# Post-norm layer of gated linear attention and a seven-product FFN: x1 sums ahead of tile 2's statistics, loads spread over the first FFN product, another order of partial products in the last pair

## What was changed

It has three parts. (1) In the first pair VectorE makes the sums of x1 between the additions of tile 2's projection, after i = 0, 2, 3 and 5, and takes tile 2's statistics in blocks 4 to 7 of the first FFN product. (2) In the SyncE queue the four ring loads go one to a block (0 to 3), the stores of the pair before one to a block (4 to 11), the loads of x for tile `b + 2` behind the blocks, and those for tile `a + 2` between the ring loads 5 to 8. (3) In the last pair the order of products is m3, m5, m7, m1, m2, m4, m6 in place of m3, m5, m7, m1, m6, m2, m4; m6 takes the preloaded weights and its own banks, tile `a` is complete with m4, and the final norms and stores go tile by tile in place of alternating.

```diff
+def order(p):
+    return ("m3", "m5", "m7", "m1", "m6", "m2", "m4") if p + 1 < NP else ("m3", "m5", "m7", "m1", "m2", "m4", "m6")
...
         def product_bank(p, m, j):
-            return bk(p, (6 if m in ("m3", "m7", "m6") else 2) + j)
+            i = order(p).index(m)
+            return bk(p, (6 if i % 2 == 0 and (i < 6 or p + 1 == NP) else 2) + j)
...
                 for o in range(13):
                     load_fc(p, o + 3)
-                    if o == 0:
-                        for m in range(4):
-                            load_ring(p, m)
-                    if p >= 1 and o in (5, 7, 9, 11):
-                        j = (o - 5) // 2
-                        store_y(a - 2, j)
-                        store_y(b - 2, j)
-                    if p + 1 < NP and o in (6, 8, 10, 12):
-                        j = (o - 6) // 2
-                        if j >= 1:
-                            if p >= 1:
-                                load_x(a + 2, j - 1)
-                            load_x(b + 2, j - 1)
+                    if o < 4:
+                        load_ring(p, o)
+                    if p >= 1 and 4 <= o < 12:
+                        store_y(a - 2 + o % 2, (o - 4) // 2)
                 if p + 1 < NP:
-                    if p >= 1:
-                        load_x(a + 2, 3)
-                    load_x(b + 2, 3)
+                    for j in range(4):
+                        load_x(b + 2, j)
...
                 for m in range(4, 28 if p + 1 < NP else 24):
                     load_ring(p, m)
+                    if 1 <= p < NP - 1 and 5 <= m < 9:
+                        load_x(a + 2, m - 5)
...
-            for j in range(4):
-                for t in (NT - 2, NT - 1):
-                    rstd(8 * (NP - 1) + 2 * j + t % 2 + 1, lc2(t, j), "ve_a2", "gp_v2", "gp_nr", "gp_r2")
+            for t in (NT - 2, NT - 1):
+                for j in range(4):
+                    rstd(8 * (NP - 1) + 4 * (t % 2) + j + 1, lc2(t, j), "ve_a2", "gp_v2", "gp_nr", "gp_r2")
...
                         wo_out(t, i)
-                        if i % 2 == 1:
+                        if i % 2 == 1 and t != 2:
                             stats1(t, i // 2)
-                        if (t, i) in ((2, 1), (b, 5)) and (t, p) != (1, 0):
+                        if p >= 1 and (t, i) == (b, 5):
                             x1_sums(p, 0)
-                        if t == 2 and i in (3, 5, 7):
-                            x1_sums(p, i // 2)
+                        if t == 2 and i in (0, 2, 3, 5):
+                            x1_sums(p, (0, 2, 3, 5).index(i))
...
+                    if p == 0 and 4 <= o < 8:
+                        stats1(2, o - 4)
...
-            for j in range(4):
-                stats2(NP - 1, j)
+            p, a, b = NP - 1, NT - 2, NT - 1
+            for j in range(4):
+                add_in(p, "m4", j)
+                for ab in range(2):
+                    e.wait_ge(s["ve_pj"], add_number(p, "m4", j, ab))
+                    if ab:
+                        e.wait_ge(s["ac_y"], 8 * (p - 1) + 2 * j + ab + 1)
+                    bn("ve_b2", lc2(a + ab, j), xr[(a + ab) % 4][:, j * 1024:(j + 1) * 1024], 0)
+                e.wait_ge(s["ve_b2"], 16 * p + 4 + 2 * j + 1)
+                e.bn_aggr(out=lnc[:, lc2(a, j) + 12:lc2(a, j) + 14],
+                          in_=lnc[:, lc2(a, j):lc2(a, j) + 12]).then_inc(s["ve_a2"], 1)
+            for j in range(4):
+                add_in(p, "m6", j)
+                e.wait_ge(s["ve_pj"], add_number(p, "m6", j, 0))
+                bn("ve_b2", lc2(b, j), xr[b % 4][:, j * 1024:(j + 1) * 1024], 1)
+                e.wait_ge(s["ve_b2"], 16 * p + 12 + j + 1)
+                e.bn_aggr(out=lnc[:, lc2(b, j) + 12:lc2(b, j) + 14],
+                          in_=lnc[:, lc2(b, j):lc2(b, j) + 12]).then_inc(s["ve_a2"], 1)
```

More of the change, by code:

```diff
@@ L170 @@
 NP = NT // 2
-PRODUCTS = ("m3", "m5", "m7", "m1", "m6", "m2", "m4")
 FC_PLACE = {"p1": 0, "p2": 1, "p3": 2, "p5": 3, "p7": 4, "p6": 5, "p4": 6}
@@ L177, with add_number, last_add @@
 SUMS = {"m5": 0, "m7": 16, "m1": 32, "m6": 48, "m2": 64}
[L180 to L190, removed]
+def order(p):
+    return ("m3", "m5", "m7", "m1", "m6", "m2", "m4") if p + 1 < NP else ("m3", "m5", "m7", "m1", "m2", "m4", "m6")
+def add_number(p, m, j, i):
+    ps = order(p)
+    return 48 * p + 4 * sum(len(ADDS[o]) for o in ps[:ps.index(m)]) + j * len(ADDS[m]) + i + 1
+def last_add(p, m, j, i):
     ab, dh, _ = ADDS[m][i]
-    out = 0
-    for o in PRODUCTS[:PRODUCTS.index(m)]:
+    ps, out = order(p), 0
+    for o in ps[:ps.index(m)]:
         for n, (ab2, dh2, _) in enumerate(ADDS[o]):
             if (ab2, dh2) == (ab, dh):
-                out = add_number(o, j, n)
+                out = add_number(p, o, j, n)
     return out
@@ L416, in load_ring @@
                     e.wait_ge(s["pe_kb"], 112 * p + 4 * (m - 3))
-                a = PLACE[PRODUCTS[m // 4]] * 8192 + m % 4 * 2048
+                a = PLACE[order(p)[m // 4]] * 8192 + m % 4 * 2048
                 e.dma_start(out=ring[m % 4], in_=wpj_s[:, a:a + 2048]).then_inc(s["pr%d" % (m % 4)], 16)
@@ L426, in store_y @@
                 if dh is None:
-                    e.wait_ge(s["ac_y"], 8 * (t // 2) + 2 * j + 1 + t % 2)
+                    e.wait_ge(s["ac_y"], 8 * (t // 2) + (2 * j + t % 2 if t < NT - 2 else 4 * (t % 2) + j) + 1)
                 e.dma_start(out=yv[:, 4 * t + j, c0:c1_], in_=xr[t % 4][:, j * 1024 + c0:j * 1024 + c1_]
@@ L528, in _ @@
                     load_fc(p, o + 3)
-                    if o == 0:
-                        for m in range(4):
-                            load_ring(p, m)
-                    if p >= 1 and o in (5, 7, 9, 11):
-                        j = (o - 5) // 2
-                        store_y(a - 2, j)
-                        store_y(b - 2, j)
-                    if p + 1 < NP and o in (6, 8, 10, 12):
-                        j = (o - 6) // 2
-                        if j >= 1:
-                            if p >= 1:
-                                load_x(a + 2, j - 1)
-                            load_x(b + 2, j - 1)
-                    if p + 1 == NP and o == 12:
-                        for j in range(4):
[L544 to L548, removed]
-                if p + 1 < NP:
-                    if p >= 1:
-                        load_x(a + 2, 3)
-                    load_x(b + 2, 3)
+                    if o < 4:
+                        load_ring(p, o)
+                    if p >= 1 and 4 <= o < 12:
+                        store_y(a - 2 + o % 2, (o - 4) // 2)
+                if p + 1 < NP:
+                    for j in range(4):
+                        load_x(b + 2, j)
+                else:
+                    for j in range(4):
+                        e.wait_ge(s["ys_0%d" % j], 16 * 3)
+                    for i in range(2):
+                        a4 = PLACE["m6"] * 8192 + i * 4096
+                        e.dma_start(out=wpl[:, i * 4096:(i + 1) * 4096], in_=wpj_s[:, a4:a4 + 4096]
+                                    ).then_inc(s["wpl"], 16)
                 for m in range(4, 28 if p + 1 < NP else 24):
                     load_ring(p, m)
+                    if 1 <= p < NP - 1 and 5 <= m < 9:
+                        load_x(a + 2, m - 5)
                     if p + 1 < NP:
@@ L566, in _ @@
             a, b = NT - 2, NT - 1
-            for j in range(4):
-                store_y(a, j)
-                if j < 3:
-                    store_y(b, j)
+            for j in range(7):
+                store_y(a + j // 4, j % 4)
             for dh in range(2):
@@ L936, in out_proj @@
                     elif t > 0:
-                        e.wait_ge(s["ve_pj"], 48 * (p - 1) + add_number("m6", i, 0))
+                        e.wait_ge(s["ve_pj"], add_number(p - 1, "m6", i, 0))
                     elif i < 2:
@@ L979, in fc_first @@
                 elif o == 1 and p >= 1:
-                    e.wait_ge(s["ve_pj"], 48 * (p - 1) + add_number("m4", 1, 1))
+                    e.wait_ge(s["ve_pj"], add_number(p - 1, "m4", 1, 1))
                 elif o == 1:
@@ L1011, in bank_free @@
                     if j < 2 and p >= 1:
-                        e.wait_ge(s["ve_pj"], 48 * (p - 1) + add_number("m4", 2 + j, 1))
+                        e.wait_ge(s["ve_pj"], add_number(p - 1, "m4", 2 + j, 1))
                     elif j < 2:
@@ L1022, in bank_free @@
                 else:
-                    before_it = {"m7": "m3", "m1": "m5", "m6": "m7", "m2": "m1", "m4": "m2"}[m]
-                    e.wait_ge(s["ve_pj"], 48 * p + add_number(before_it, j, len(ADDS[before_it]) - 1))
+                    i = order(p).index(m)
+                    before_it = order(p)[5 if i == 6 and p + 1 < NP else i - 2]
+                    e.wait_ge(s["ve_pj"], add_number(p, before_it, j, len(ADDS[before_it]) - 1))
             def product(p, m, js):
-                i = PRODUCTS.index(m)
-                last = m == "m4" and p + 1 == NP
+                i = order(p).index(m)
```

(42 more changed lines are left out.)

## The computation

```python
# attention: q, k, v, g, gk from x; gated linear attention in chunks; o -> RMS norm * silu(g)
x = _layernorm(x + o.reshape(B, L, DV) @ Wo)                 # x1; L 2048, width 1024, DV 2048
h = x @ fake_quant(W_fc).T + b_fc + 2 * (x @ A_fc.T) @ B_fc.T      # 1024 -> 4096
h = gelu(h, exact)
h = h @ fake_quant(W_proj).T + b_proj + 2 * (h @ A_proj.T) @ B_proj.T   # 4096 -> 1024
y = _layernorm(x + h)
```

## The kernel as it stood

| what | value |
| --- | --- |
| median of 3 runs | 1954.7 us (1953.51 to 2004.38) |
| the profiled execution: time, span | 1951.83 us, 1949.4 us (core 3) |
| spans of the 8 cores | 1934.0 to 1949.4 us |
| TensorE busy | 1892.0 us, 97% |
| VectorE, ScalarE, GpSimd busy | 65%, 45%, 33% |
| HBM traffic | 173 GB/s over the span |
| landing of a first-product load (896 KB) | 6.6 us median |
| landing of a ring load (512 KB) | 4.7 us median |
| highest slice of the DMA's rate | 272 GB/s |

### One profiled run, no edit

How to read it: one execution, slowest core, us unless ns; L and a number is a source line. 1 busy time by engine, 2 the same in 40 slices (tenths; PEclk the granted TensorE clock), 3 DMA queues, 4 the chain that set the end, 5 groups by cost and what they waited for, 6 DMA issues and landing times.

```text
span 1949.4 us, 35065 instructions; the slowest of 8 cores (1934.0 to 1949.4 us)
## 1 busy us (share of the span) xinstructions
PE 1892.0 (97%) x9279; PEld 855.1 (44%) x9279; DVE 1261.8 (65%) x2212; ACT 885.5 (45%) x1398; POOL 640.0 (33%) x883
## 2 busy tenths in 40 slices
PE   7999999999999999999999999999999999999997
PEld 3444444444444444444434444444444444444443
DVE  2567777778877777765455584756556566465584
ACT  3566765667676667652225500472013730127402
POOL 3323222225445554543290000290012810026401
PEclk9999999999999999999999999999999999999999
DMA  9956563548755564669935488385963759726653
GB/s 156 174 164 171 170 194 108 147 141 234 216 174 166 169 171 136 171 173 221 211 100 177 142 204 245 126 267 172 272 148 117 231 196 243 203 52 217 197 160 119
DMA packets 211308, 343.79 MB, mean 176 GB/s; under 512 B 113216, under 2 KB 148288, under 8 KB 208896
## 3 DMA queue, kind: packets, MB, share of 16 engines
q1 hardware_dynamic: 207216, 320.16, 56.8%
q0 software_dynamic: 3904, 21.40, 6.7%
HBM read 270.36 MB, written 67.11 MB: 173 GB/s over the span
## 4 chain that ended last, share of the span: by engine, by line
PE 82%; DMA 7%; issue 3%; DVE 2%; SPq 2%; POOL 2%; ACT 1%; DVEq 0%; ACTq 0%; POOLq 0%
PE r L745 11%; PE r L865 10%; PE r L1050 9%; PE r L841 9%; PE r L956 9%; PE o L1050 5%; PE o L956 4%; PE r L947 4%; DMA wts<-wfc_s 3%; PE psc L1050 2%; PE pt L1050 2%; PE r L915 2%; PE pt L956 2%; PE psc L956 2%; PE o L895 2%
## 5 line engine op out<-in xcount | busy, mean ns | idle before, releaser
L674 POOL TENSOR_SCALAR lnc<-lnc 128x1 f32<-128x1 f32 x64 | 15.2, 237 | 739.2 <-DVE lnc L1448 528.5
L865 PE MATMUL r<-wts,mem 128*128 128x512 bf16 x1024 | 243.8, 381 | 4.5 <-DMA cols<-bfc 3.0
L841 PE MATMUL r<-wts,mem 128*128 128x512 bf16 x1000 | 236.2, 379 | 0.0
L745 PE MATMUL r<-mem,wts 128*128 128x512 bf16 x1008 | 227.7, 379 | 3.6 <-ACT mem L1142 1.9
L656 POOL TENSOR_SCALAR cols<-cols 128x1 f32<-128x1 f32 x128 | 29.4, 230 | 465.1 <-ACT mem L1151 461.7
L1403 DVE SCALAR_TENSOR_TENSOR mem<-mem,cols,r 128x512 bf16<-128x512 bf16 x224 | 157.2, 743 | 29.2 <-PE r L915 28.6
L610 POOL TENSOR_SCALAR mem<-mem,cols 128x128 bf16<-128x128 bf16 x240 | 146.2, 620 | 51.8 <-DVE mem L1286 40.0
L1188 ACT ACTIVATE wts<-mem,lnc 128x1024 bf16<-128x1024 f32 x24 | 29.4, 1239 | 285.9 <-POOL lnc L680 266.1
L1050 PE MATMUL r<-mem,wts 128*128 128x512 bf16 x512 | 152.6, 379 | 0.0
L745 PEld LDWEIGHTS r<-mem,wts 128*128 128x128 bf16 x1008 | 98.5, 98 | 122.4 <-issue 4.5
L841 PEld LDWEIGHTS r<-wts,mem 128*128 128x128 bf16 x1000 | 97.6, 98 | 116.2 <-issue 0.2
(11 more groups left out here) (190 smaller groups left out, 3594.0 us busy)
## 6 DMA issues: line engine op xcount, KB each, us to landing
wts<-wfc_s SPq DMA_DIRECT2D x64, 896.0 KB, 6.6
mem<-wpj_s SPq DMA_DIRECT2D x108, 512.0 KB, 4.7
mem<-WfcT SPq DMA_DIRECT2D x64, 512.0 KB, 4.8
mem<-WpjT SPq DMA_DIRECT2D x64, 512.0 KB, 4.5
og_s<-mem SPq DMA_DIRECT2D x128, 128.0 KB, 4.8
wts<-wo_s SPq DMA_DIRECT2D x32, 512.0 KB, 8.9
mem<-xin SPq DMA_DIRECT2D x24, 512.0 KB, 7.9
y<-mem SPq DMA_DIRECT2D x24, 512.0 KB, 7.8
```

What stands on the lines that cost most here:

```text
L745: mm = e.matmul(out=dst[:], lhsT=wt[:, o * 1024 + k * 128:o * 1024 + (k + 1) * 128], rhs=xT[t % 2][:, k * 512:(k + 1) * 512], start=(k == ...
L841: mm = e.matmul(out=R[0][:], lhsT=x0[:, k * 512 + c * 128:k * 512 + (c + 1) * 128], rhs=wv[:, h * 4096 + k * 512:h * 4096 + (k + 1) * 512] ...
L865: mm = e.matmul(out=R[1][:], lhsT=x0[:, k * 512 + c * 128:k * 512 + (c + 1) * 128], rhs=wg[:, h * 4096 + k * 512:h * 4096 + (k + 1) * 512] ...
```

## Measured

The edit saved 1.2% of the run time.

The changed kernel takes 1930.5 us, against 1953.5 us before on the same chip: ratio 0.9882, 95% interval 0.9860 to 0.9905. In some executions the cores of one die run at a lower granted clock throughout; all times and ratios here leave these out. The profiled execution of the change took 1930.38 us, its spans go from 1918.2 to 1928.7 us (1934.0 to 1949.4 before).

The account below looks back on a forecast made before the run. TensorE, busy for 97% of the span, was taken to bound the kernel. Sums (4.0 + 2.5 us), loads (10 us) and tail (3 us) came to 19 to 20 us less, so 1935 us, range 1927 to 1946 us.

Parts of the forecast that it names:

- The sums of x1: Before pair 0's first FFN product: moving VectorE's sums ahead of tile 2's statistics removes 4.0 us wait plus 2.5 us slow matmuls.
- The loads: First FFN product: one extra transfer per block removes most of 12 us of load waits; 10 us counted on the slowest core.
- The slow clock: First FFN product: about 1 us of slow clock after each of the two longest load waits goes too.
- The tail: End of the last pair: with m6 last, VectorE does four fewer additions and GpSimd's queue is shorter, 3 us.
- The four additions: Tail: with m6 last, VectorE does four additions of 0.73 us fewer behind the last product's first addition.
- Cores that wait less were to gain less and then set the end: Across cores, on the loads: those with shorter waits gain less than the slowest core's 10 us, and then set the end.
- The way to the other side: First FFN product: about 40 loads each land 1.3 us late, 52 us less 10 gained: 1997 us; slower by over 2%, 0.02.

## Afterwards

### Why the prediction was right in direction and 3 to 4 us short

The prediction was 1935 us, 19 to 20 us less than before, in a range of 1927 to 1946 us; measured were 1930.5 us, 23 us less. The main cause of the gain is the spread of the loads over the first FFN product. With the loads put back to their old places in the queue (all but two in the last pair), and the rest of the change kept, the kernel took 1942.7 us against 1929.9 us for the full change on the same chip, ratios to before of 0.9948 and 0.9875 with intervals that don't overlap: 12.8 of about 23 us.

- **The sums of x1.** The prediction said that the 4.0 us wait ahead of pair 0's first FFN product goes, with 2.5 us of slow matmuls behind it. This held. With the sums alone put back that stage took 101.8 us in the mean of the cores in place of 95.5, the 4.0 us wait stood there again on every core, and the slow matmuls behind it cost 1.7 to 2.9 us. (The prediction read 1.86 us for a slow group of four; from start to start such a group takes 1.7 us, and only that gives 2.5 us for three.) The statistics of tile 2, moved into the blocks of that product, cost nothing: the stage takes 95.5 to 95.6 us on every core with them in it.
- **The loads: right mechanism, mis-sized terms.** The prediction counted 10 us on the slowest core: most of 12 us of waits for first-product loads, and about 1 us of slow clock behind each of the two longest. The slow clock was set too low: on the slowest core before, the matmuls behind these two waits (4.0 and 2.9 us) lost 1.55 and 1.7 us. With the four ring loads put back in a row it was 2.6 us on one core, behind a 3.9 us wait, where TensorE's granted clock was 0.50, its 1.2 GHz level. More of the waits went than was counted, too: from 12.4 to 1.5 us. From the slowest core before to the slowest after, the first products took 21.4 us less, of which 6.6 are the sums' and 14.8 the loads'; the second products took 5.1 us more, which the prediction put at nothing. So the net of these two executions, 9.7 us, comes near the 10 us by luck: two misses cancel. In the time the loads were worth 12.8 us.
- **What was given back.** The prediction did not see that TensorE would wait more for the ring loads of the second FFN product (512 KB each): 3.0 us after and 1.7 us before in the mean of the cores, 3.8 and 0.6 us on the slowest; the three stages concerned take 1.5 to 2.4 us more than before. It is not the moved loads of x: with stores and loads of x put back alone the waits stayed, 3.1 us in the mean. With the ring loads put back in a row they fell to 1.3 us in the mean (255.5 us for the three stages, 258.2 and 259.1 with the change), though the slowest core still waited 3.8 us. Why single ring loads in the first product lead to waits in the second was not isolated. The traces give a lead that no run tests: with single ring loads two neighbouring cores begin pair 0's second product 1.4 to 3.6 us apart, each on its own clock, and 4.5 to 8.3 us apart with the ring loads in a row, where the later one has already waited; cores that are closer may collide more.
- **The tail: mis-sized.** The prediction said 3 us, from four additions fewer behind the last product and a shorter GpSimd queue. With the order alone put back the tail is 5.1 us longer in the mean of the cores (112.6 against 107.5). VectorE works without a pause of over 0.3 us from its first addition of the next-to-last product to its last aggregate, so this stretch sets the end: 17.6 us with the change and 21.8 without it, 4.2 us less. The four additions, which follow each other at 0.66 us, are 2.6 of it; that the rest of VectorE's work would stand closer, with 0.8 us of pauses in place of 1.8, was left out. Behind the last aggregate another 0.9 us went, 5.6 in place of 6.5 us, which the prediction named and gave next to nothing. A wait of 1.1 us that TensorE had for the bank of m2 went as well, but it lay beside this path.
- **Cores that wait less were to gain less and then set the end.** Only the first held. Cores 0, 5 and 7, which waited least for first-product loads before (2.4 to 4.1 us), gained 13.8 to 16.6 us, cores 3 and 4 some 25 us. But the three are the first to end after, and the slowest, 1 and 6, are those with 3.8 and 6.1 us of waits for ring loads.
- **The way to the other side**, every first-product load late by 1.3 us because of one extra transfer beside it, did not come: their median landing is 6.1 us, against 6.6 before, and the waits for them on the slowest core fell from 12.4 to 1.5 us.

Measured one by one in their stages, over the mean of the cores, the sums give 6.3 us, the loads 5.5 net and the tail 5.1, in all 16.9, where the mean span of the cores fell from 1941.9 to 1922.9 and 1925.0. In that measure the three parts weigh about alike. By the time of the slowest core the loads weigh most, since their waits strike some cores and not others: over the executions counted, the slowest core lay 10.0 us above the mean of the cores with all loads put back, and 4.4 us with the change.

### What to carry to other kernels

A burst of transfers that isn't urgent, queued ahead of one that is, delays that one: behind four loads of 512 KB in a row a load of 896 KB landed after 8.4 us on one core and 11.3 on its neighbour, where the median with the change was 6.1 us. With one extra transfer to each block of work the waits for these loads fell from 12.4 to 1.5 us on the slowest core (3.5 us in a repeat). Price a wait of TensorE of some 4 us at 5.6 to 7 us, with the 1.6 to 3.0 us that the matmuls behind such waits lost in these traces (behind two shorter ones, of 2.9 and 3.6 us, nothing was lost), and look at all cores: where waits strike some of them, the slowest one moves by more than the mean. For the end of a kernel, count all the work that the post-processing engine still has queued when the last product starts, not only the last product's own.

### What the runs showed of the hardware

Bursts on two neighbouring cores seem to slow each other, and the later one pays. With the four ring loads in a row, on each of the four pairs (0 and 1, 2 and 3, and so on) one core waited 3.2 to 3.9 us for its loads in pair 0's first product and the other 0.4 to 1.0 us, and it was always the one that began the stage later on its own clock. In the trace of before and with all loads put back, too, the later core of each of the four pairs waited longer. Core 4 moved 415 GB/s as its burst began, core 5 behind it 265 GB/s with its DMA engines 99% busy, and 381 to 392 GB/s as core 4 finished; the load behind the burst landed after 8.42 and 11.30 us. The cores' clocks start with their own spans, so the overlap is inferred from the rates, not seen on one clock. The Trainium skill, page "HBM Reference", section "Specifications (TRN2)", says that the two cores of an HBM domain share its bandwidth, about 358 GB/s each with both streaming and about 425 for one alone. By that rule a pair that bursts together should be slower on both cores; the trace agrees with the sharing as far as it goes (415 GB/s at the start, 265 behind the neighbour), while the split was uneven, with the core that came first ahead. No run separates the sharing of HBM from another cause that the two cores may have in common.
